# Where a graph layer's side work is put between the blocks of an adjacency count

## What was changed

The transposes of fc go ahead of adjacency block 0 (their load is issued after three of the five pairs of x tiles), those of x behind blocks 0 and 2, h0 begins behind block 1, and five y1 tiles instead of four are computed among the blocks, each in two halves of two matmuls, behind blocks 15 to 24. DVE computes the rows' 1/std after the first 8 visits instead of after 10. The banks are given out anew.

```diff
-        PIECES = {0: all_of("bias", 1) + all_of("fct", K), 1: [("xT", t) for t in range(T // 2)],
-                  2: [("xT", t) for t in range(T // 2, T)]}
-        for i in range(K * B):
-            PIECES.setdefault(3 + i, []).append(("h0", i))
-        EARLY = 4
+        FRONT = all_of("fct", K)
+        PIECES = {0: [("xT", t) for t in range(T // 2)] + all_of("bias", 1),
+                  1: [("h0", 0)], 2: [("xT", t) for t in range(T // 2, T)] + [("h0", 1)]}
+        for i in range(2, K * B):
+            PIECES.setdefault(1 + i, []).append(("h0", i))
+        EARLY = 5
         for t in range(EARLY):
-            PIECES.setdefault(NB - 2 * (EARLY - t), []).append(("y1", t))
+            PIECES.setdefault(NB - 2 * (EARLY - t), []).append(("y1 begun", t))
+            PIECES.setdefault(NB - 2 * (EARLY - t) + 1, []).append(("y1", t))
...
         later = itertools.cycle((6, 7, 3, 4, 5))
+        for product in FRONT:
+            put(product, next(later))
         for n in range(NB):
             put(("adj", n), n % 3)
             for product in PIECES[n]:
-                put(product, next(later))
-        TAIL = ([("y1", 4), ("most", 0), ("norm", 0)] + [("y1", t) for t in range(5, T)]
+                if product[0] != "y1 begun":
+                    put(product, next(later))
+        TAIL = ([("most", 0), ("norm", 0)] + [("y1", t) for t in range(EARLY, T)]
                 + all_of("deg", len(DEGS)) + [("size", 0)])
         held = [place["y1", t][0] for t in range(EARLY)]
-        spare = [b for b in range(3, BANKS) if b not in held][0]
-        later = itertools.cycle([0, 1, 2] + held)
+        spare = (NB - 3) % 3
+        near = [(NB - 2) % 3, (NB - 1) % 3]
+        later = itertools.cycle(near + held)
         for product in TAIL:
             put(product, next(later) if product[0] in ("y1", "size") or product[1] > 0 else spare)
...
-        later = itertools.cycle([2, *held[:3], 1, 0, held[3], spare])
+        later = itertools.cycle(held[2:5] + near + held[0:2] + [spare])
         for product in all_of("agg1", K * B) + all_of("y2", T) + [("size", 1)]:
             put(product, next(later))
...
@@ PE @@
-            def through(stage, t, cols, w):
-                wait_bank(pe, stage, t)
-                for k in range(K):
+            def through(stage, t, cols, w, ks=range(K)):
+                if ks[0] == 0:
+                    wait_bank(pe, stage, t)
+                for k in ks:
                     mm = nc.tensor.matmul(...)
-                fill(mm, stage, t)
+                if ks[-1] == K - 1:
+                    fill(mm, stage, t)
...
+            pe.wait_ge(fcw_in, 16)
+            for _, i in FRONT:
+                wait_bank(pe, "fct", i)
+                for k in range(K):
+                    mm = nc.tensor.transpose(bank("fct", i)[:, k * P:(k + 1) * P],
+                                             fcw[:, i, k * P:(k + 1) * P], ident[:, :])
+                fill(mm, "fct", i)
...
@@ ACT: fct is copied out of PSUM ahead of block 0, not behind it @@
+            for i in range(K):
+                fct_out(i)
             scaled(w11, (1.0 - ALPHA) * BETA[0], w11_in, scaled11)
...
@@ DVE @@
             one_hot(0, 1)
-            one_hot(1, 2, range(2))
             dve.wait_ge(std_ready, 1)
             nc.vector.reciprocal(rstd[0:R, :], rstd[0:R, :]).then_inc(scale_ready, 1)
...
-            one_hot(1, 2, range(2, RING))
-            one_hot(2, 3)
+            one_hot(1, 3)
```

More of the change, by code:

```diff
@@ L507, in _ @@
             for n in range(T // 2):
+                if n == 3:
+                    sp.dma_start(fcw, fc_w.rearrange("(k p) d -> p k d", p=P)).then_inc(fcw_in, 16)
                 for a, b in ROWS_SPLIT:
                     sp.dma_start(xr[a:b, 2 * n:2 * n + 2, :], x_v[a:b, 2 * n:2 * n + 2, :]).then_inc(x_in[n], 16)
-            sp.dma_start(fcw, fc_w.rearrange("(k p) d -> p k d", p=P)).then_inc(fcw_in, 16)
             at = 0
@@ L679, in h0_block @@
                         wait_emptied(pe, "xT", t)
-                    if n == 0:
-                        for o in range(K):
-                            wait_emptied(pe, "fct", o)
+                if n == 0:
+                    wait_emptied(pe, "fct", f)
                 wait_bank(pe, "h0", i)
@@ L732, in _ @@
                                                  ident[0:3 * K + G, 0:3 * K + G]), "bias", 0)
[L733 to L740, removed]
                     elif stage == "xT":
@@ L745, in _ @@
                         h0_block(i)
-                    else:
+                    elif stage == "y1 begun":
                         if i == 0:
@@ L749, in _ @@
                             wait_first(pe, "h0", K * B)
-                        through("y1", i, h0T, w11)
+                        through("y1", i, h0T, w11, range(K // 2))
+                    else:
+                        through("y1", i, h0T, w11, range(K // 2, K))
             for stage, i in TAIL:
@@ L1061, in _, with fct_out @@
             BETA = [math.log(LAMBDA / layer + 1.0) for layer in (1, 2)]
+            def fct_out(i):
+                wait_filled(act, "fct", i)
+                empty(nc.scalar.copy(fct[:, :, i * P:(i + 1) * P],
+                                     bank("fct", i).rearrange("p (k d) -> p k d", k=K)), "fct", i)
+            for i in range(K):
+                fct_out(i)
             scaled(w11, (1.0 - ALPHA) * BETA[0], w11_in, scaled11)
@@ L1069, in _ @@
                 for stage, i in PIECES[n]:
-                    if stage == "y1":
+                    if stage in ("y1", "y1 begun"):
                         continue
@@ L1074, in _ @@
                         empty(nc.scalar.copy(bias[:, :], bank("bias", 0)[:, 0:3 * K + G]), "bias", 0)
-                    elif stage == "fct":
-                        empty(nc.scalar.copy(fct[:, :, i * P:(i + 1) * P],
-                                             bank("fct", i).rearrange("p (k d) -> p k d", k=K)), "fct", i)
                     elif stage == "xT":
```

## The computation

```python
def _gcn2_layer(h, h0, src, dst, norm, w1, w2, b, layer):
    beta = float(np.log(LAMBDA / layer + 1.0))
    x = h * norm
    agg = jax.ops.segment_sum(x[src], dst, num_segments=h.shape[0]) * norm
    f = agg * (1.0 - ALPHA)
    f0 = h0 * ALPHA
    rst = (1.0 - beta) * f + beta * (f @ w1) + (1.0 - beta) * f0 + beta * (f0 @ w2) + b
    return jax.nn.relu(rst)

def _L0_gnn_ref(feat, ...):
    h = feat @ fc_w.T + fc_b
    norm = jnp.clip(segment_sum(ones, dst), 1.0, None)[:, None] ** (-0.5)
    res = _gcn2_layer(h, h, src, dst, norm, w1_1, w2_1, b_1, layer=1)
    return _gcn2_layer(res, h, src, dst, norm, w1_2, w2_2, b_2, layer=2)

x = x + _L0_gnn_ref(_layernorm(x), src, dst, ...)
x = x + _L0_ffn_ref(_layernorm(x)[None], ...)[0]     # an LSTM over the 1250 rows
```

## Where the time went without the edit

| | before |
|---|---|
| time, median of 3 (lowest to highest) | 856.69 us (856.20 to 856.99) |
| profiled execution | 857.25 us, its span 855.5 us |
| PE busy | 813.9 us, 95% of the span |
| DVE, ACT, POOL busy | 563.7, 457.4, 248.7 us |
| PE in the chain that ended last | 90% of the span |
| adjacency blocks and side work on PE | 11 to 137 us |
| rest of TAIL; gather of layer 1 begins | 138.6 to 166 us; 168.9 us |

### Its profile

The page is one execution under the profiler, slowest core; times in us unless marked ns, Lnnn a source line. Parts: engine busy times, 40 slices in busy tenths (PEclk is TensorE's granted clock), DMA queues, the critical chain, the costliest instruction groups (busy, mean ns, idle before and its releaser), DMA issues.

```text
span 855.5 us, 13350 instructions
## 1 busy us (share of the span) xinstructions
PE 813.9 (95%) x4144; PEld 472.9 (55%) x4144; DVE 563.7 (66%) x1060; ACT 457.4 (53%) x941; POOL 248.7 (29%) x410
## 2 busy tenths in 40 slices
PE   3789999899999999999999999999999998999996
PEld 1344534455544444445455476666667776666674
DVE  6976765393022644523332279999995878999996
ACT  7733633320022301125565379999983334888794
POOL 3432210000000000001121146666662223666552
PEclk9999999999999999999999999999999999999999
DMA  9100001000000341111111069000000000000003
GB/s 267 59 1 1 0 1 62 2 1 1 1 0 0 95 140 36 37 33 42 50 49 38 0 269 330 4 1 1 1 2 1 1 2 1 1 1 1 1 1 122
DMA packets 18589, 35.37 MB, mean 41 GB/s; under 512 B 1282, under 2 KB 9662, under 8 KB 18145
## 3 DMA queue, kind: packets, MB, share of 16 engines
q1 hardware_dynamic: 18526, 34.55, 12.4%
HBM read 19.18 MB, written 15.36 MB: 40 GB/s over the span
## 4 chain that ended last, share of the span: by engine, by line
PE 90%; DVE 5%; issue 2%; ACT 1%; DMA 0%; POOLq 0%; POOL 0%; DVEq 0%; SPq 0%
PE ps L962 27%; PE ps L877 16%; PE ps L664 8%; PE ps L908 6%; PE ps L789 5%; PE ps L813 5%; PE ps L685 4%; PE ps L822 4%; PE ps L721 4%; PE ps L798 4%; PE ps L894 2%; DVE arena L1337 2%; PE ps L922 1%; DVE arena L1336 1%; PE ps L958 1%
## 5 line engine op out<-in xcount | busy, mean ns | idle before, releaser
L617 POOL TENSOR_TENSOR arena<-arena 128x313 f32<-128x313 f32 (+1 forms) x144 | 109.3, 759 | 500.2 <-ACT arena L1188 414.2
L962 PE MATMUL ps<-arena 128*128 128x313 f16 (+1 forms) x1792 | 248.2, 296 | 2.6 <-ACT ps L1207 1.8
L962 PEld LDWEIGHTS ps<-arena 128*128 128x128 f16 x1792 | 166.7, 97 | 83.9 <-ACT ps L1207 18.3
L1186 ACT ACTIVATE arena<-arena 128x939 f32<-128x939 f32 (+1 forms) x144 | 142.1, 987 | 84.1 <-DVE arena L1509 41.3
L1536 DVE TENSOR_TENSOR_SCAN arena<-arena 128x313 f32<-128x313 f32 (+1 forms) x144 | 150.1, 1043 | 7.3 <-POOL arena L617 7.1
L1522 DVE SCALAR_TENSOR_TENSOR arena<-ps,arena 128x936 f32<-128x936 f32 (+3 forms) x116 | 133.8, 1153 | 11.6 <-PE ps L894 7.8
L877 PE MATMUL ps<-arena 128*128 128x512 f32 (+1 forms) x384 | 134.6, 512 | 0.0
L877 PEld LDWEIGHTS ps<-arena 128*128 128x128 f32 x384 | 72.3, 189 | 61.3 <-issue 61.1
L1336 DVE TENSOR_SCALAR arena<-arena 125x500 bf16<-125x500 int16 x208 | 72.0, 346 | 26.2 <-PE ps L721 24.0
L664 PE MATMUL ps<-arena 128*125 128x512 f32 x160 | 73.0, 613 | 1.7 <-ACT arena L1068 1.3
L1211 ACT ACTIVATE arena<-arena 128x313 f32<-128x313 f32 (+1 forms) x144 | 66.5, 462 | 8.6 <-DVE arena L1536 4.4
(11 more groups left out here) (188 smaller groups left out, 870.9 us busy)
## 6 DMA issues: line engine op xcount, KB each, us to landing
zx_kept<-arena SPq DMA_DIRECT2D x1, 10000.0 KB, 27.5
arena<-in_L_gnn_w SPq DMA_DIRECT2D x4, 1024.0 KB, 13.1
arena<-in_x SPq DMA_DIRECT2D x5, 448.0 KB
x_kept<-arena SPq DMA_DIRECT2D x10, 224.0 KB
arena<-x_kept SPq DMA_DIRECT2D x1, 2240.0 KB
out<-arena SPq DMA_DIRECT2D x5, 448.0 KB
arena<-in_L_ffn_W_f SPq DMA_DIRECT2D x8, 256.0 KB, 2.7
arena<-in_L_ffn_W_i SPq DMA_DIRECT2D x8, 256.0 KB, 3.0
```

The costliest lines, as they stand in the source:

```text
L617: nc.gpsimd.tensor_tensor(g[:, 1, :], g[:, 1, :], g[:, 3, :], ALU.mult).then_inc(ig_ready, 1)
L962: mm = nc.tensor.matmul(ps[:, 4 * (n % 2) + q, 0:w], w_part[part][:, k, q, j * P:(j + 1) * P], oper[sw.source][:, k, a:a + w], start=(part ...
L1186: nc.scalar.activation(g[:, 0:3, :], z[:, 0:3, :], ACT.Sigmoid).then_inc(unit_gated, 1)
```

## Timing with the edit

New time over old: 1.008, so slower.

| | before | changed |
|---|---|---|
| time, median (lowest to highest) | 856.84 us (855.79 to 857.49) | 864.17 us (861.55 to 866.52) |
| ratio to before, 95% interval | | 1.008 (1.0064 to 1.0096) |
| span of the profiled execution | 855.5 us | 862.7 us |
| PE, DVE, ACT busy | 813.9, 563.7, 457.4 us | 818.3, 563.1, 456.9 us |
| last h0 product ends, visits left | 104.0 us, 27 | 100.8 us, 34 |

The kernel is 0.8% slower. Where the two timelines part is read by taking the same event in both. At the gather they are 6.36 us apart, at the LSTM 6.24 us, at the end of the span 7.2 us.

What follows compares the result with a forecast made beforehand. The prediction put the whole part on PE's path, with the same matmuls, so only idle PE time could change. Its terms, +1 - 1.5 + 3.6, gave about 3 us slower: 859.7 us, range 855.5 to 863.0.

Steps and rivals of the forecast that it cites:

- PE's wait in front of the gather: First gather: two of its three banks held "deg" 1 and 2, read by DVE until 172.5 us; 3.6 us of new waiting.
- the end of block 24: Blocks up to 24: y1 halves spread the cover, blocks 13 and 14 have none; within 2 us of before, likelier 1 us later.
- the saving behind block 24: Before "most": half a y1 tile, begun at once, is done by 140.85 us, when the input is ready; 1.2 to 1.7 us saved.

## Looking back

### Why the prediction was partly right, and where it was wrong

The main cause of the slowdown of 7.3 us is the order in which PSUM banks are handed to the first gather products. Two of the three banks that the first gather needs had held "deg" 1 and 2, which DVE reads only between two halves of its splitting work. PE's wait in front of the gather rose from 2.62 to 6.52 us, and PE has no slack behind it to make that up (from 180 to 500 us it is busy 318.6 of 320 us, before and after). With nothing but other banks the changed kernel fell from 864.2 to 859.7 us; with nothing but such a bank order the kernel before rose from 857.6 to 861.9 us. The prediction named this wait at 3.6 us; it measured 3.9 us in the trace, and 4.3 to 4.5 us in the two medians. The mechanism and its size held.

The second cause is the earlier fc, x and h0: alone they made the kernel 0.5% slower (861.9 against 857.6 us, 1.0031 to 1.0069), of which 3.0 us stand at the gather and the rest, behind it, is open. From the last h0 product on, PE is held by its instruction stream, 0.93 us a visit and some 0.65 us a block, though two visit matmuls take only 0.43 us without gaps. DVE's one-hot tiles are not what it waits for: in the changed kernel the last of them was ready at 131.5 us and PE's last two visits began at 138.3 us. Long h0 products hide that; moved two blocks forward they end 3.2 us earlier, but leave seven visits and two blocks behind them, 7.8 us of stream instead of 3.0 us of matmuls. Giving those two blocks side work of their own, with no more work in all, did not help (860.4 against 859.7 us). The Trainium skill says, on its page "Advanced Engine Details and Errata", section Sequencer and Instruction Queues, that a sequencer pushes engine instructions into a queue and works off control instructions itself, and gives TensorE's queue as 64 deep. The trace agrees in kind: before, four or five visits of matmuls followed without a gap behind a whole y1 tile of 3.5 us or more (five behind the one that ended at 116.7 us, four behind the one that ended at 123.3 us), and only then did the gaps return. How deep the queue is no run here shows.

The halves of y1 are good by themselves: alone they make the kernel 0.23% faster (0.9968 to 0.9987), and block 24 ends 2.8 us earlier. Blocks 15 to 24 then go at the pace of the instruction stream (30.4 us), while whole tiles of 3.5 us held them up (33.1 us). Of these 2.7 us, 1.7 are the last tile, which takes 3.5 us instead of 1.8 us with only two visits left behind it. The rest lies around the first whole tile, which took 4.5 us, part of it at a granted clock of 0.50; that is read from the trace and not isolated. DVE stood idle there for 4.0 us, waiting for ring slots that PE had not read, but this held nothing up: the tiles that it wrote right behind that wait, by 118.4 us, were those of a visit that PE began at 124.2 us.

The prediction put the end of block 24 at about 1 us later. With the same side work and other banks it was 1.0 us later (138.1 us), in the profiled execution of the changed kernel 2.0 us (139.1 us). The gap between those two is there from the start: the fc transposes, which wait for their load, began at 13.46 us in the one and at 14.29 us in the other, and h0 ended at 99.8 and 100.8 us. In two more kernels with the same early part they began at 12.96 and 13.10 us, and h0 ended at 99.5 and 99.4 us. So this term held, but its spread was left out: the change puts the arrival of a load, which differs from execution to execution, on PE's path, where before these transposes stood behind block 0, at 29.7 us.

The step that failed outright is the saving behind block 24, where half a y1 tile in place of a whole one was to give 1.2 to 1.7 us. Up to "most" it held: block 24 to "most" took 3.8 us in place of 5.0 us. But the whole tile had also kept PE at work up to "most" and the "norm" products right behind it. Without it PE was idle for 1.79 us before "most", the granted clock was 0.50 (1.2 GHz) from 144.1 us on, and the 20 "norm" products took 3.89 us against 2.39 us. So the step saved 1.2 us and lost 1.5 us; with the halves alone "norm" took 4.17 us, likewise at 0.50. The loss goes with the missing tile in every run: from "most" to the size product it was 25.5 us in all four kernels with half a tile there, whatever else they changed, and 23.9 us in all three with a whole one, 1.65 us less. In each of the four, PE was idle for 1.79 us right before "most", and the granted clock then stayed at 0.50 about twice as long (144.1 to 150.9 us in the changed kernel) as in the three (144.9 to 148.3 us before), which had no idle time there. That the idle time brought the clock down is argued from this, no run changes the idle time alone.

The ledger at the gather: 2.0 - 1.2 + 1.5 + 0.15 (the tiles behind) + 3.9 = 6.35 us, where 6.36 us were measured. The prediction had 1 - 1.5 + 3.6, about 3 us. Of the profiled span's 7.2 us another 0.9 us arose within the LSTM's sweeps, in code that the change doesn't touch; its cause stays open, and spans of other executions of the changed kernel went from 859.7 to 864.7 us. So 859.7 us was forecast, slower was right, and the loss of 7.3 us was more than twice the forecast 3.0 us: 1.5 us of it is the clock at "norm", which had no term, 1.0 us the late load, 0.9 us the open rest, and the remaining 0.9 us small excesses of the other terms and the difference of span and median.

### What to carry to other kernels

When buffers are handed out in a ring, look up, for the first consumers of a stretch in which an engine has no slack, which product had their buffer last and when that product is read; one line that swapped banks was worth 4.3 to 4.5 us here. Where an engine is held by its own instruction stream in short loops, long instructions pay only while loop work is left to hide under them: count the iterations left behind the last long piece, and cut the remaining pieces small. Work that seems to lie in the shadow of a wait may be what keeps TensorE at its higher clock: here taking it away saved 1.2 us and cost 1.65 us.

### What the runs showed that was not expected

- Each part beside the kernel before: +4.3 us (banks), +4.3 us (earlier fc, x and h0) and -2.2 us (halves), together +6.4 us, against +7.3 us for all of them.
- The fc transposes take 3.65 us in front of block 0 and 1.97 us behind it, the same 16 instructions.
- Halving the clock hardly slows PE where its instruction stream binds. With the earlier fc, x and h0 alone, between 103.4 and 115.5 us, visits came every 0.93 us, as at 2.4 GHz, with the matmuls drawn out over the gaps (0.6 us each and not 0.37 us, granted clock 0.50); the same low clock cost 1.5 us in 2.4 us of dense small products ("norm").
- A low clock behind the 6.52 us wait cost next to nothing that the wait before didn't cost already: the gather's first 120 products took 22.91 us, before 23.08 us, with the granted clock at 0.50 in their first 3.0 and 3.3 us. In the kernel before with the "deg" banks it was at 0.50 in their first 6 us, and they took 24.36 us: the same wait of 6.6 us can cost another 1.3 us.
